# Embedding lookups by matmul: three bf16 table parts against one float32 table

**Profile.** One profiled execution on the slowest core, in us unless ns is written; L12 is line 12 of the kernel. 1 busy time (PEld: TensorE's weight loads), 2 busy tenths in 40 slices (PEclk: granted clock), 3 DMA queues, 4 the chain that ended last, 5 costly groups with the idle time before them and its releaser, 6 DMA issues.

```text
span 626.1 us, 14530 instructions
## 1 busy us (share of the span) xinstructions
PE 438.4 (70%) x6420; PEld 341.5 (55%) x6420; DVE 169.0 (27%) x663; ACT 140.0 (22%) x301; POOL 284.5 (45%) x295
## 2 busy tenths in 40 slices
PE   4674114665858496786858596695948778599878
PEld 3451003554647374574647475583737666488767
DVE  5861101231303232240323222231422314122102
ACT  4740002120303122130112112130212203023222
POOL 6877770363535536163544626354552626400000
PEclk9887555896969788795969778695978969699899
DMA  7833220121111201011111201112110111100000
GB/s 270 280 98 88 51 54 4 28 74 33 45 30 36 75 24 46 20 52 52 44 36 26 81 20 47 26 36 68 36 43 15 46 27 40 30 9 4 2 2 2
DMA packets 13824, 31.32 MB, mean 50 GB/s; under 512 B 5561, under 2 KB 6210, under 8 KB 13762
## 3 DMA queue, kind: packets, MB, share of 16 engines
q0 software_dynamic: 9216, 18.89, 11.7%
q1 hardware_dynamic: 4546, 11.50, 5.4%
HBM read 30.36 MB, written 0.01 MB: 49 GB/s over the span
## 4 chain that ended last, share of the span: by engine, by line
PE 62%; issue 21%; another core or an unknown queue 10%; POOL 3%; ACT 2%; DMA 1%; DVE 0%
PE p_hot L315 29%; PE pgram L331 14%; PE ph L375 7%; PE p_fetch L299 5%; PE pmix L386 4%; POOL emb L279 3%; DMA emb<-tbl,ids_sb 1%; PE pmix L394 1%; ACT xt L633 1%; PE pmix L348 1%; PE pmix L358 1%; ACT h L696 0%; PE pgram L421 0%; DMA ids_sb<-ids 0%
## 5 line engine op out<-in xcount | busy, mean ns | idle before, releaser
L279 POOL DMA_INDIRECT emb<-tbl,ids_sb x288 | 283.7, 985 | 263.8 <-PE p_fetch L299 163.5
L315 PE MATMUL p_hot<-onehot,parts 128*128 128x256 bf16 x1536 | 221.0, 304 | 34.5 <-issue 23.4
L315 PEld LDWEIGHTS p_hot<-onehot,parts 128*128 128x128 bf16 x1536 | 163.3, 109 | 86.3 <-issue 49.1
L539 DVE TENSOR_SCALAR onehot<-ids,row_of 128x256 bf16<-128x256 int16 x512 | 109.4, 296 | 346.7 <-PE p_hot L315 210.2
L331 PE MATMUL pgram<-xt 128*32 128x26 f32 x4096 | 87.6, 206 | 108.1 <-issue 105.7
L331 PEld LDWEIGHTS pgram<-xt 128*32 128x32 f32 x4096 | 66.6, 121 | 132.5 <-issue 128.4
L633 ACT ACTIVATE xt<-p_hot 128x256 f32<-128x256 f32 x64 | 41.5, 648 | 333.9 <-PE p_hot L315 221.8
L633 ACT ACTIVATE xt<-p_fetch 128x512 f32<-128x512 f32 (+1 forms) x80 | 52.5, 658 | 53.8 <-PE p_fetch L299 51.5
L299 PE MATMUL p_fetch<-ident,emb 128*128 128x128 f32 x288 | 46.2, 279 | 8.5 <-DMA emb<-tbl,ids_sb 7.4
L375 PE MATMUL ph<-late,w_sb 128*128 128x256 f32 (+1 forms) x180 | 43.2, 385 | 0.6 <-ACT h L696 0.6
L299 PEld LDWEIGHTS p_fetch<-ident,emb 128*128 128x128 f32 x288 | 34.7, 144 | 11.6 <-DMA emb<-tbl,ids_sb 8.2
(11 more groups left out here) (56 smaller groups left out, 127.5 us busy)
## 6 DMA issues: line engine op xcount, KB each, us to landing
emb<-tbl,ids_sb POOLq DMA_INDIRECT x288
emb<-tbl SPq DMA_DIRECT2D x8, 512.0 KB
ids<-ids_hot SPq DMA_DIRECT2D x8, 512.0 KB
dense_sb<-dense_t SPq DMA_DIRECT2D x2, 512.0 KB, 4.7
w_sb<-w1p SPq DMA_DIRECT2D x1, 768.0 KB
w_sb<-w SPq DMA_DIRECT2D x1, 512.0 KB
w_sb<-w1a SPq DMA_DIRECT2D x1, 256.0 KB
h<-w1b SPq DMA_DIRECT2D x1, 256.0 KB
```

Of the source, the lines that this page charges most:

```text
L279: pool.indirect_dma_start(out=emb[:, i % PLACES, n, :], out_offset=None, in_=tables[f], in_offset=bass.IndirectOffsetOnAxis(ap=ids_sb[:, t ...
L315: last = pe.matmul(p_hot[:, at % 2, 0:WIDE], parts[:, table, part, v, :], onehot[:, at % RING, v, :], start=(half == 0 and part == 0 and v ...
L539: last = dve.tensor_scalar(onehot[:, at % RING, v, :], ids_16[:, k % 2, table, :], row_of[:, v:v + 1], None, ALU.is_equal)
```

**Old kernel.**

- median of 3 runs: 626.04 us (621.55 to 627.86)
- the profiled execution: 627.98 us, span 626.1 us
- granted TensorE clock, mean: 0.823
- TensorE matmul busy: 438.4 us, 70% of the span
- TensorE weight load busy: 341.5 us, 55%
- GpSimd busy: 284.5 us, 45%
- VectorE busy: 169.0 us, 27%
- ScalarE busy: 140.0 us, 22%
- chain that ended last: PE 62%, issue 21%, another core or an unknown queue 10%

**Reference program.**

```python
# 2048 samples, width 128, 26 tables; VOCAB between 1000 and 125000 rows
e = jnp.stack([tbl_f[ids[:, f]] for f in range(26)], axis=1)
combined = jnp.concatenate([dense[:, None, :], e], axis=1)      # 2048 x 27 x 128
inter = jnp.einsum('bfd,bgd->bfg', combined, combined)          # 27 x 27 products
z = jnp.concatenate([dense, inter[:, triu_i, triu_j]], axis=1)  # 351 pairs
h = jnp.concatenate([z, dense], axis=1)
h = jnp.maximum(h @ W_top1 + b_top1, 0.0)                       # 607 -> 512
h = jnp.maximum(h @ W_top2 + b_top2, 0.0)                       # 512 -> 256
y = h @ W_top3                                                  # 256 -> 1
```

**Change tried.** Tables stay in float32 in SBUF and the one-hots are float32, so a lookup is 8 float32 matmuls. The making of the three parts goes, with its waits and staging buffers, and so do the early dense products: layer 1 takes its dense chunk as a fourth chunk in every batch. The ring of gather places has 15 places for 13, and the gathers no longer wait for the staging space that lay in it. The one-hot signal comes once per lookup, not per half. The loads at the start are in another order. The same eight tables are looked up.

```diff
-PLACES = 13
+PLACES = 15
...
-        parts = sb("parts", [P, NHOT, 3, VC, D], BF16)
-        onehot = sb("onehot", [P, RING, VC, WIDE], BF16)
+        table_sb = sb("table_sb", [P, NHOT, VC, D])
+        onehot = sb("onehot", [P, RING, VC, WIDE])
...
-                if i == PLACES - 4:
-                    pool.wait_ge(s_rest, NHOT)
...
-            def look(k, table, halves=(0, 1)):
-
-                at = LOOK_AT[k] + table
-                for half in halves:
-                    if half == 0:
-                        wait(pe, s_x_hot, at - 1)
-
-                    if k == 0 or half == 0:
-                        pe.wait_ge(s_hot, 2 * at + 1 + half if k == 0 else 2 * at + 2)
-                    for part in range(3):
-                        if k == 0 and half == 0 or k == 1 and half == 0 and part == 2:
-                            pe.wait_ge(s_part[part], table + 1)
-                        for v in range(half * VH, half * VH + VH):
-                            last = pe.matmul(p_hot[:, at % 2, 0:WIDE], parts[:, table, part, v, :], onehot[:, at % RING, v, :],
-                                             start=(half == 0 and part == 0 and v == 0),
-                                             stop=(half == 1 and part == 2 and v == VC - 1))
-                    if half == 1:
-                        last.then_inc(s_looked, 1)
+            def look(k, table):
+
+                at = NHOT * k + table
+                wait(pe, s_x_hot, at - 1)
+                if k == 0:
+                    pe.wait_ge(s_table[table], 16)
+                pe.wait_ge(s_hot, at + 1)
+                for v in range(VC):
+                    last = pe.matmul(p_hot[:, at % 2, 0:WIDE], table_sb[:, table, v, :], onehot[:, at % RING, v, :],
+                                     start=(v == 0), stop=(v == VC - 1))
+                last.then_inc(s_looked, 1)
...
-            def dense_part(i):
-
-                j, m = DENSE_PARTS[i]
...
             def layer1(b, part):
                 n = width(b)
-                chunks = K1 if BATCHES[b][0] >= EARLY else KP
...
-                    for c in range(chunks):
+                    for c in range(K1):
...
-            for g in range(FIRST[1]):
-                if g < NFIRST:
-                    look(0, g)
-                turn(0, g)
-                if g >= 2:
-                    dense_part(g - 2)
-            for table in range(FIRST[1], NFIRST):
+            for table in range(NHOT):
                 look(0, table)
-                dense_part(table - 2)
-            for i in range(NFIRST - 2, len(DENSE_PARTS)):
-                dense_part(i)
+                if table % 2 == 1:
+                    turn(0, table // 2)
+            turn(0, NHOT // 2)
...
-            def first_rest(n):
...
-            def last_part(n):
...
-            def add_dense(b, part):
...
-            def round_table(n):
...
-            def round_rest(n):
...
-            def copy_dense_part(i):
```

More of the change, by code:

```diff
@@ L34 @@
 SLOT_FEATURE = [0] + [f + 1 for f in FETCHED] + [f + 1 for f in LOOKED]
-NFIRST = 8
 def groups_of(t):
     slots = list(range(1, 1 + NFETCH))
[L42 to L46, removed]
+    return [slots[a:a + PER_GROUP] for a in range(0, NFETCH, PER_GROUP)]
 GROUPS = [(t, slots) for t in range(TILES) for slots in groups_of(t)]
 FIRST = [[t for t, _ in GROUPS].index(t) for t in range(TILES)] + [len(GROUPS)]
-PLACES = 13
+PLACES = 15
 ROWS_AT = [16 * sum(len(s) for _, s in GROUPS[i % PLACES:i + 1:PLACES]) for i in range(len(GROUPS))]
-PER_PAIR = [NFIRST] + [NHOT] * (TILES // 2 - 1)
-LOOK_AT = [sum(PER_PAIR[:k]) for k in range(TILES // 2 + 1)]
+STEP = NHOT // 2
 RING = 4
-VH = VC // 2
 XT = 4
@@ L77 @@
 LOADS = 5
-EARLY = 8
-WIDE_PART = 512
-DENSE_PARTS = [(j, m) for j in range(EARLY * P // WIDE_PART) for m in range(M1)]
 BATCHES = [(t, t + 1) for t in range(0, TILES - 2, 2)] + [(TILES - 2,), (TILES - 1,)]
@@ L113, in build @@
         emb = sb("emb", [P, PLACES, PER_GROUP, D])
-        parts = sb("parts", [P, NHOT, 3, VC, D], BF16)
-        onehot = sb("onehot", [P, RING, VC, WIDE], BF16)
+        table_sb = sb("table_sb", [P, NHOT, VC, D])
+        onehot = sb("onehot", [P, RING, VC, WIDE])
         xt = sb("xt", [P, XT, ROW])
-        stage = emb[:, PLACES - 4:PLACES, :, :].rearrange("p (k c) f d -> p k (c f) d", k=2)
         late = sb("late", [P, NJ * SLOTS + KP * WIDE + M2 * WIDE])
-        rest = late[:, 0:2 * VC * D].rearrange("p (k c d) -> p k c d", k=2, c=VC)
         turned = late[:, 0:NJ * SLOTS].rearrange("p (j g) -> p j g", j=NJ)
@@ L130, in build @@
         w1b_sb = h1[:, 0:N1 // WIDE, :].rearrange("p m s -> p (m s)")
-        dense_1 = sb("dense_1", [P, M1, EARLY * P])
         w2_sb = sb("w2_sb", [P, K2, N2])
@@ L153, in build @@
         s_w1 = sem("s_w1")
[L154 to L159, removed]
+        s_table = [sem(f"s_table{n}") for n in range(NHOT)]
         s_hot = sem("s_hot")
@@ L211, in load_ids_hot @@
                 if k >= 2:
-                    sp.wait_ge(s_hot, 2 * LOOK_AT[k - 1])
+                    sp.wait_ge(s_hot, NHOT * (k - 1))
                 sp.dma_start(ids_16[:, k % 2, :, :].rearrange("p n s -> p (n s)"),
@@ L216, in load_table @@
             def load_table(n):
[L217 to L220, removed]
+                sp.dma_start(table_sb[:, n, :, :],
+                             hot_tables[n].rearrange("(p c) d -> p c d", c=VC)).then_inc(s_table[n], 16)
             def load_dense(half):
@@ L231, in _ @@
             sp.dma_start(ids_sb[:, 0, :], ids[:, 0, :]).then_inc(s_ids[0], 16)
+            load_ids_hot(0)
             load_table(0)
-            load_ids_hot(0)
             load_table(1)
+            sp.dma_start(ids_sb[:, 1:TILES, :], ids[:, 1:TILES, :]).then_inc(s_ids[1], 16)
+            for n in range(2, 6):
+                load_table(n)
+            load_dense(0)
+            for n in range(6, NHOT):
+                load_table(n)
+            load_ids_hot(1)
             sp.dma_start(w1_sb[:, KP, :], w1a).then_inc(s_w1ab, 16)
             sp.dma_start(w1b_sb, w1b).then_inc(s_w1ab, 16)
[L237 to L243, removed]
             load_dense(1)
-            for n in range(6, NHOT):
-                load_table(n)
             loads = [(w1_sb[:, 0:KP, :], w1p.rearrange("(c p) n -> p c n", p=P)),
@@ L324, in gram @@
                     pe.wait_ge(s_x_fetch, FIRST[t + 1])
-                    pe.wait_ge(s_x_hot, LOOK_AT[t // 2 + 1])
+                    pe.wait_ge(s_x_hot, NHOT * (t // 2 + 1))
                     pe.wait_ge(s_x_dense, t + 1)
@@ L340, in turn_pairs @@
                 wait(pe, s_pe, t)
-                if t == 0:
-                    pe.wait_ge(s_dense_1, len(DENSE_PARTS))
                 if t < TILES - 1:
@@ L367, in layer1 @@
                 else:
-                    pe.wait_ge(s_x_hot, LOOK_AT[-1])
+                    pe.wait_ge(s_x_hot, NHOT * (TILES // 2))
                 if (b, part) == (0, 0):
                     pe.wait_ge(s_weights, 16 * LOADS)
-                    pe.wait_ge(s_dense_1, len(DENSE_PARTS))
+                    pe.wait_ge(s_dense[0], 16)
+                    pe.wait_ge(s_w1, 1)
                 for at, m in enumerate(PARTS[part]):
-                    for c in range(chunks):
+                    for c in range(K1):
                         rhs = pairs_t[:, c, 0:n] if c < KP else dense_sb[:, P * BATCHES[b][0]:P * BATCHES[b][0] + n]
                         last = pe.matmul(layer1_bank(b, part)[:, at * n:at * n + n], w1_sb[:, c, bass.ts(m, P)], rhs,
-                                         start=(c == 0), stop=(c == chunks - 1))
+                                         start=(c == 0), stop=(c == K1 - 1))
                 last.then_inc(s_l1, 1)
@@ L459, in _ @@
                     look(k, 3)
-                    for g in range(4, FIRST[t + 1] - FIRST[t]):
-                        turn(t, g)
+                    turn(t, 4)
                 else:
@@ L516, in copy, with make_hot @@
                 return dve.tensor_copy(dst, src)
-            def first_rest(n):
[L519 to L523, removed]
-            def last_part(n):
[L526 to L541, removed]
+            def make_hot(k, table):
+                at = NHOT * k + table
+                if table == 0:
+                    dve.wait_ge(s_ids_hot[k % 2], 16 * (k // 2 + 1))
+                wait(dve, s_looked, at - RING + 1)
+                for v in range(VC):
+                    last = dve.tensor_scalar(onehot[:, at % RING, v, :], ids_16[:, k % 2, table, :], row_of[:, v:v + 1],
+                                             None, ALU.is_equal)
+                last.then_inc(s_hot, 1)
             def make_hot_until(at, end):
[L545 to L548, removed]
+                for n in range(at, min(end, NHOT * (TILES // 2))):
+                    make_hot(n // NHOT, n % NHOT)
+                return max(at, min(end, NHOT * (TILES // 2)))
             def flip(t):
@@ L581, in _ @@
             dve.wait_ge(s_row_of, 1)
```

(65 more changed lines are left out.)

**Forecast.** The prediction took TensorE to set the steady pace, by arithmetic and by issue gaps blamed on late instructions during gathers. It summed 626 + 15 (lookups) + 7 (dense chunk) - 8 (start) = 640 us, range 602 to 670.

**Effect.** Change in run time: +3.8%.

| | before | after |
|---|---|---|
| median of 10 runs | 623.8 us (619.49 to 629.97) | 647.04 us (644.71 to 651.35) |
| span of the profiled execution | 626.1 us | 646.1 us |
| granted TensorE clock, mean | 0.823 | 0.847 |
| first Gram product, start | 108.89 us | 106.72 us |
| from there to the first layer 2 | 115.9 us | 129.4 us |

The ratio is 1.0384, 95% interval 1.0335 to 1.0433: slower by 23 us. Between the two profiled executions it is 20 us: the first Gram product comes 2.2 us earlier, the way from there to the first layer 2 is 13.5 us longer, the four pairs behind it are 13.5 us longer (75.2 us for 71.8 a pair), and the end is 4.9 us shorter.

The account below looks back on a forecast made before the run.

Parts of the forecast that it names:

- 0.84 us more for each lookup: Lookups: sixteen float32 passes of 256 columns take 3.46 us, 24 bf16 ones 2.62 us, so 0.84 us more each.
- about 2 us more for each of two that start at the low clock: Two of a pair's eight lookups start at the low clock (4.95 us before); with them a pair gains 9 us.
- 7 of those 9 us: Per pair of tiles: fewer instructions and slower consumption give fetch time, so 7 of 18.2 us of issue gaps go.
- The net: Per pair of tiles: 2 us more after the gaps shrink, some 15 us over the run.
- TensorE running out of fetched instructions: Issue gaps among Gram matmuls, up to 1.11 us each: instructions run out while gathers occupy the DMA engines.
- 32 instructions for 48: Each lookup needs 32 instructions, weight loads included, for 48; counted against the longer stream.
- its strongest alternative, 590 us: Whole loop bound by instruction supply; a twelfth fewer instructions gives about 590 us; faster by over 1%: 0.30.
- The 7 us for the dense share of layer 1: Dense chunk returns to layer 1 of four batches: 32 passes at 0.216 us, 7 us more.
- The 8 us saved at the start: Start: table splitting and early dense products go, but the gathers blamed for issue waits stay, so only 8 us saved.
- the 626 taken: Whole run: 626 us as the time of the kernel before, to which the terms are added.
- the 15 forecast: Lookups over the whole run: some 15 us more, from net 2 us a pair.

**Why the prediction was right, and which terms were off.**

**The main cause.** The forecast was 640 us, slower, because a float32 lookup streams longer. The change measured 647.04 us for 623.8 (ratio 1.0384). With the lookups alone put back to 24 bf16 passes (over one rounded table, so the sum of three parts is left out) the changed kernel took 628.27 us, so 18.8 us of the loss are the form of the lookup (17.8 by the ratios, 1.0384 less 1.0098). With the dense products alone moved to layer 1 the kernel before took 624.56 us for 622.59, 2.0 us. Some 2 to 3 us remain (23.2 less 18.8 or 17.8 less 2.0); the ring of places doesn't make them (13 places gave a ratio of 1.0374), and no run isolates them.

**The price of a lookup.** The prediction took 0.84 us more for each lookup from layer 2's 3.46 us and the bf16 lookup's 2.62 us, and about 2 us more for each of two that start at the low clock, 9 us a pair. The first price held: with the later gathers left out, so that TensorE never stood, a pair's lookups took 6.9 us more, 0.86 us each. The second did not: the two lookups behind gaps took 5.14 and 5.38 us where the bf16 ones took 4.45 and 4.93, 0.69 and 0.45 us more, at a granted clock of 0.71 and 0.68 for 0.61 and 0.54. In the trace a float32 matmul of 256 columns is two records of 0.216 us (3.46 us over 16), four times a bf16 one (0.109 us, 2.62 us over 24). The Trainium skill, "FP8 and Floating Point Precision", section "TensorE Precision Notes", has true FP32 as four passes through the array; by that rule 8 float32 matmuls cost 32 bf16 ones, and the trace agrees.

**What the gaps hide.** The prediction let 7 of those 9 us vanish in TensorE's issue gaps, so that 2 us a pair were left. The net held and both terms were too large. From 24 bf16 passes to float32, all else as in the changed kernel, four pairs in the middle went from 73.4 to 75.2 us each, 1.8 us; the chain's lookups rose by 6.4 us a pair and its issue fell by 4.0. That the two errors cancel is luck. The pair grew by 3.4 us over the kernel before (71.8 us), and the other 1.6 us are there with bf16 lookups too. In that run layer 1's first half took 4.75 and 6.20 us in two pairs in a row, behind gaps, where the kernel before with the dense products moved took 3.65.

Without the later gathers, in one run of each kernel, the whole change cost 8.6 us a pair (49.35 us for 40.72, dense chunk included), and 43.4 us from the first Gram product to the end, where 22.2 us show with them. So about half of it is hidden. Where the gaps went can be read in one pair: issue fell from 17.9 to 14.1 us, and 3.1 of these 3.8 us had lain inside bf16 lookups among gathers, one of which was drawn out to 6.91 us. Float32 lookups in these pairs had no gap. The gaps among the Gram products fell only from 14.7 to 14.1 us. Layer 1 gave part back: behind longer gaps its first half ran at a lower clock (granted 0.64), 5.72 us for 16 records.

**Gathers make the gaps, but not by late instructions.** The prediction read the gaps as TensorE running out of fetched instructions while gathers run. That gathers make them is shown: with the later gathers left out, the chain has no issue left and the Gram half takes 1.22 us unbroken. The instruction packets speak against the rest of that reading. The change has 496 matmul records fewer and as many weight loads, and 4 packets fewer on the queue of TensorE's instructions, 47 for 51. None of its packets moved between 268 and 279 us of the changed kernel, yet TensorE went through seven gaps there and issued Gram products after each. None moved between 10 and 80 us either, with gaps of up to 2.43 us between single records, nor from 58 to 102 us of the kernel before with the dense products moved, where Gram products went out one record every 1.4 to 2.8 us. An engine that has run out can't go on before the next packet, so these gaps are no waits for one. The Trainium skill, "Runtime: NRT & Kernel Launch", section "Instruction fetch mechanics", says that instructions come by DMA in blocks of 256, the cost mostly hidden. The packets agree with the block (992 by 256 is 3.9), and these stretches with the hidden cost. By which other way the gathers hold up TensorE's issue stays open.

**Fewer instructions.** The prediction counted 32 instructions for 48 as a gain, and its strongest alternative, 590 us, had instruction supply as the bound of the whole loop. That fell: 16 bf16 passes, with as many instructions as the float32 lookup, took 613.93 us where before took 629.65 (ratio 0.9754). At equal instructions the longer stream costs 6.3 points, about 39 us. From float32 to 24 bf16 passes the time fell by 2.9 points, with 0.84 us less stream a lookup and 16 instructions more; from 24 to 16 it fell by 3.4 points, with 0.87 us less and 16 instructions fewer. The difference of the two steps is inside the intervals of the ratios, so no gain from the number of instructions shows.

**The dense chunk and the start.** The 7 us for the dense share of layer 1, moved into the loop, were too many: alone it cost 2.0 us and left the pair at 71.8 us. The 8 us saved at the start were too many as well: the first Gram product came 2.2 us earlier (106.72 for 108.89), and the first layer 2 came 11.3 us later (236.09 for 224.76). The splitting went, but ScalarE then stood for 35.09, 11.26 and 21.75 us, named "remote" (another core or an unknown queue), most of it while the gathers filled the ring. With the lookups put back to bf16 the first Gram product came 10.4 us earlier than before (98.48 us), and even so the first layer 2 came at 225.97 us, no earlier than before.

**The sum.** It was 7.0 us low. The base was 2.2 us lower than the 626 taken, the lookups cost 3.8 us more than the 15 forecast, the dense chunk 5.0 less, and the start with all that no run isolates, forecast at 8 us saved, came to 2.4 us lost, 10.4 more. That these come so near to nothing is in part luck.

**What to carry to other kernels.**

Price a change of number format by records of the same shape in the same trace (0.216 us for a float32 pass, 0.109 us for a bf16 pass), then ask which part of the extra time falls into stretches where the engine stands anyway. A run that takes away the suspected cause of those stretches, in both kernels, gives the full price (43 us from the first Gram product on) beside the one that shows (22 us). Work that is removed from the start can be worth little: Gram products that began 51.6 us earlier brought 7.2 us at the first layer 2, because they went out slowly while the gathers still ran. Before gaps are put down to late instructions, look whether instruction packets arrive when the gaps end.

**What the runs showed of the hardware that was not expected.**

Gathers that keep the DMA engines only 15% busy (224.76 to 511.93 us of before, 40 GB/s) cost TensorE more than four tenths of the pair: 71.7 us with them, 40.7 us without. The gaps that they make in TensorE's issue come and go while no packet of TensorE's instructions moves.

The period of a pair did not follow TensorE's work below some level. The kernel before (40.7 us of work without gaps), the one with the dense chunk late (42.4 us, as the pair of before without late gathers took from 305.17 to 347.56 us, where layer 1 has its fourth chunk) and the one with 16 bf16 passes (35.4 us, an estimate: 42.4 less eight times 0.87) all took 71.7 to 71.8 us. Only the float32 lookups, with 49.35 us, lifted it to 75. The changed kernel with 24 bf16 passes doesn't fit: by count it has the work of the second of these, and its pairs alternate between 72.4 and 74.4 us. What sets the 71.7 us was not isolated; with 16 bf16 passes 11.5 us of the pair's chain are waits for another core or an unknown queue.
